# Second norm's statistics on ScalarE, norm scale and shift on GpSimd, loads reordered, last two pieces summed in fp32

**Profiler page.** The page is one execution under the profiler, slowest core; times in us unless marked ns, Lnnn a source line. Parts: engine busy times, 40 slices in busy tenths (PEclk is TensorE's granted clock), DMA queues, the critical chain, the costliest instruction groups (busy, mean ns, idle before and its releaser), DMA issues.

```text
span 123.7 us, 2421 instructions; the slowest of 8 cores (118.8 to 123.7 us)
## 1 busy us (share of the span) xinstructions
PE 103.2 (83%) x836; PEld 83.6 (68%) x836; DVE 86.8 (70%) x189; ACT 64.2 (52%) x119; POOL 61.7 (50%) x66
## 2 busy tenths in 40 slices
PE   0279947999798599949799997799999999999960
PEld 0179726998796476828678774487887878878530
DVE  5634798869977956797958189538999345976710
ACT  0744511663956584758433544648653755535410
POOL 4390007968572979464920043824691744744800
PEclk9999997569999958999855599999999999999997
DMA  3922399200184980000000000000000000110002
GB/s 92 218 68 77 106 162 157 31 0 5 42 179 135 240 307 15 0 0 5 0 0 5 0 3 0 0 0 5 0 0 0 0 0 0 39 45 5 0 0 85
DMA packets 7673, 6.27 MB, mean 51 GB/s; under 512 B 646, under 2 KB 6894, under 8 KB 7662
## 3 DMA queue, kind: packets, MB, share of 16 engines
q1 hardware_dynamic: 6911, 5.64, 18.5%
q10 hardware_dynamic: 751, 0.49, 1.8%
HBM read 3.08 MB, written 0.52 MB: 29 GB/s over the span
## 4 chain that ended last, share of the span: by engine, by line
PE 61%; DVE 13%; issue 8%; DMA 7%; ACT 4%; POOLq 1%; SPq 1%; ACTq 1%; POOL 1%; DVEq 0%
PE pv_ps L803 9%; PE exp_ps L788 5%; DMA qkv_s<-in_qkv 4%; DVE nm L620 3%; DMA qk_in<-qk_part 3%; PE score_ps L763 3%; PE acc_ps L879 3%; PE acc_ps L753 3%; PE acc_ps L881 2%; PE acc_ps L880 2%; PE pv_ps L753 2%; PE score_ps L865 2%; PE exp_ps L866 2%; PE exp_ps L865 2%; PE score_ps L866 2%
## 5 line engine op out<-in xcount | busy, mean ns | idle before, releaser
L418 POOL TENSOR_TENSOR hid_lo<-hid,hid_hi 128x512 fp32r<-128x512 f32 x17 | 21.9, 1294 | 16.5 <-ACT hid_hi L528 13.7
L302 POOL TENSOR_TENSOR kz<-qk_in,mask_s 112x1232 fp32r<-112x1232 f32 x6 | 13.5, 2260 | 12.0 <-DMA qk_in<-qk_part 10.3
L475 ACT ACTIVATE pT<-exp_ps 128x512 f32<-128x512 f32 (+1 forms) x24 | 13.6, 591 | 9.2 <-PE exp_ps L788 9.1
L788 PE MATMUL exp_ps<-qk_in,kz 112*128 112x128 f32 (+1 forms) x96 | 14.8, 298 | 0.7 <-ACT pT L475 0.7
L788 PEld LDWEIGHTS exp_ps<-qk_in,kz 112*128 112x128 f32 (+1 forms) x96 | 12.6, 200 | 3.2 <-issue 1.8
L528 ACT CAST hid_hi<-hid 128x512 fp32r<-128x512 f32 x18 | 11.1, 620 | 5.5 <-PE acc_ps L881 2.8
L591 DVE TENSOR_REDUCE mx<-score_ps 128x8 f32<-128x616 f32 x16 | 12.7, 794 | 1.8 <-PE score_ps L763 1.6
L597 DVE RECIPROCAL rden<-pv_ps 128x128 f32<-128x128 f32 x8 | 7.7, 956 | 6.3 <-PE pv_ps L803 6.3
L763 PE MATMUL score_ps<-kz,qk_in 96*128 96x308 f32 x32 | 9.1, 371 | 3.2 <-DMA qk_in<-qk_part 1.6
L399 POOL TENSOR_SCALAR ve<-mv 128x1 f32<-128x1 f32 x8 | 1.8, 219 | 19.4 <-DVE mv L616 19.4
L620 DVE SCALAR_TENSOR_TENSOR nm<-mv,rs 128x1 f32<-128x1 f32 x8 | 8.1, 1011 | 0.5 <-POOL rs L401 0.5
(11 more groups left out here) (174 smaller groups left out, 262.9 us busy)
## 6 DMA issues: line engine op xcount, KB each, us to landing
qk_in<-qk_part SPq DMA_DIRECT2D x12, 128.0 KB, 3.3
qk_in<-qk_part SPq DMA_DIRECT2D x12, 77.0 KB, 2.9
win_f<-in_win SPq DMA_DIRECT2D x2, 288.0 KB, 3.9
vin_f<-in_vin SPq DMA_DIRECT2D x2, 288.0 KB, 3.9
wout_f<-in_wout SPq DMA_DIRECT2D x2, 288.0 KB, 5.0
out<-win_f SPq DMA_DIRECT2D x2, 256.0 KB, 2.3
x_s<-in_x SPq DMA_DIRECT2D x2, 128.0 KB, 3.1
x_s<-in_x SPq DMA_DIRECT2D x1, 256.0 KB, 5.5
```

Source lines behind the costliest of these rows:

```text
L302: return eng.tensor_tensor(kz[:, n % 4, :, :].rearrange("p u (l k) -> p u l k", l=QUART), qk_in[:, j, :, 2 * TOK + KEYS * i:2 * TOK + KEYS ...
L418: pool.tensor_tensor(hid_lo[:, s, :], hid[:, s, :], hid_hi[:, s, :].bitcast(F32), ALU.subtract).then_inc(pool_lo_ok, 1)
L475: act.activation(pT[rows, n % 2, 4 * c:4 * c + 4, :], exp_bank(i)[rows, :].rearrange("p (t q) -> p t q", t=4), ACT.Exp, scale=SCALE).then_ ...
L788: last = pe.matmul(exp_bank(i)[0:w, 128 * t:128 * t + 128], kz[:, n % 4, u, TILE * b:TILE * b + w], qk_in[:, n // 2, u, TOK * (n % 2):TOK ...
```

**Old kernel.**

| | before |
|---|---|
| median of the timed runs | 126.85 us (126.75 to 126.96) |
| the profiled execution's own time | 125.51 us |
| span of its slowest core (of 118.8 to 123.7) | 123.7 us |
| TensorE matmul busy | 103.2 us (83%) |
| VectorE busy | 86.8 us (70%) |
| ScalarE busy | 64.2 us (52%) |
| GpSimd busy | 61.7 us (50%) |
| TensorE busy and granted clock, 20 to 30 us | 10.0 us, 0.66 |
| TensorE busy and granted clock, 60 to 70 us | 8.96 us, 0.55 |
| TensorE busy and granted clock, 90 to 105 us | 15.0 us, 1.00 |
| TensorE busy, 20 to 78 us | 51.5 us |
| first key projection on TensorE starts, behind the load of its weights | 6.94 us |
| one key operation on GpSimd (x6, mean) | 2.26 us |

**Task.**

```python
def layernorm(x):                       # over the 128 features, eps 1e-5
    return (x - mean(x)) / sqrt(var(x) + eps)

# x (64, 128, 128), ctx (64, 77, 128), 16 heads of 8
x = x + cross_attention(layernorm(x), ctx, w_q, b_q, w_kv, b_kv, w_out, b_out)

def ffn(x):                             # 16 experts of 64 hidden, 4 chosen
    g = sigmoid(x @ gate_w.T)
    topv, topi = top_k(g, 4)
    combine = zeros_like(g).at[rows, topi].add(topv / sum(topv))
    h = silu(x @ e_win) * (x @ e_vin) * combine     # of each expert
    routed = sum over experts of h @ e_wout
    shared = silu(x @ ws_in) * (x @ vs_in) @ ws_out # 128 hidden
    return shared + routed
x = x + ffn(layernorm(x))
```

**Patch.** The first norm's shift moves from VectorE to GpSimd. The second norm's mean and variance come from two ScalarE passes, a row sum and a row sum of squared differences; GpSimd forms scale and shift from them. The context comes in three loads in place of two, the bias of the values moves from one weight tensor to another, and the loads are issued in another order. Sixteen matmuls on zeros open TensorE's list. The second group's shared piece becomes its last. The last two pieces are multiplied in plain fp32, by tokens, with neither rounding nor remainder, into banks of their own; the sum of the other seven is added by a matmul with the identity, and the last store is in two parts. The lists of all four engines are reordered throughout; what is shown of them is the parts named here.

```diff
-TILE_OF = [SHARED] + list(range(SHARED))
+
+TILE_OF = [SHARED] + 2 * list(range(SHARED)) + [SHARED]
 PIECES = NG * HT
 HBUF, TBUF = 4, 2
+
+BY_TOKENS = (PIECES - 2, PIECES - 1)
+LAST_SUM = (HT - 1, BY_TOKENS[0] - 1)
...
-DVE_LOW = (17,)
+DVE_LOW = (14, 15)
...
+warm:0 warm:1 warm:2 warm:3 warm:4 warm:5 warm:6 warm:7 warm:8
+warm:9 turn_k:0 warm:10 warm:11 warm:12 warm:13 warm:14 warm:15 project_k:0
+project_v:0 project_v:1 turn_q:0 turn_k:1 turn_k:2 project_q:0 project_v:2 project_v:3 project_k:1
...
+down:14 down:15 down_tokens:16 down_tokens:17 turn_sum:17
...
+expo:5 sum2:0 high_q:2 maxima:2 high_k:3 square2:0 expo:6 expo:7 turned_q:3
+expo:8 maxima:3 sum2:1 high_q:3 square2:1 expo:9 expo:10 expo:11 norm2:0
+norm2:1 sum2:2 maxima:4 ffn_in:0 expo:12 expo:13 square2:2 expo:14 sum2:3
+maxima:5 square2:3 split_high:0 expo:15 expo:16 norm2:2 expo:17 norm2:3 sum2:4
...
+times_value:12 residual2:8 weigh:13 times_value:13 weigh:14 times_value:14 weigh:15 times_value:15 low:14
+low:15 weigh:16 times_value:16 times_value:17 residual2:17
...
+keys:4 minus_mean2:0 keys:5 with_bias:1 minus_mean2:1 scale2:0 keys:6 keys:7 minus_mean2:2
+ffn_in_low:0 minus_mean2:3 scale2:1 split_low:0 minus_mean2:4 split_low:1 ffn_in_low:1 minus_mean2:5 scale2:2
+split_low:2 minus_mean2:6 low:0 minus_mean2:7 scale2:3 low:1 ffn_in_low:2 ffn_in_low:3 low:2
+low:3 low:4 low:5 low:6 low:7 low:8 low:9 low:10 low:11
...
+        def tokens_bank(b):
+
+            return (pv_ps, score_ps)[b // 2][:, D * (b % 2):D * (b % 2) + D]
...
             load_x(0, 0, 2)
+            sp.dma_start(ctx_s[:, 4:, :], ctx_d[4:].rearrange("b t d -> t b d")).then_inc(ctx_in[2], 16)
             load_x(1, 2, 4)
-            load_x(2, 4, 8)
-            sp.dma_start(ctx_s[:, 4:, :], ctx_d[4:].rearrange("b t d -> t b d")).then_inc(ctx_in[1], 16)
...
             spread_keys(0)
             spread_queries(0)
-            sp.dma_start(out_w_s[:, :], out_w_d).then_inc(o_in, 16)
+            load_x(2, 4, 8)
...
-            for g in range(NG):
-                sp.wait_ge(out_ok, g + 1)
-                sp.dma_start(out_d[GROUP * g:GROUP * g + GROUP].rearrange("b t d -> t b d"),
-                             out_s[:, g, :].rearrange("t (b d) -> t b d", b=GROUP)).then_inc(stored, 16)
-            sp.wait_ge(stored, NG * 16)
+            def store(i, a, b):
+
+                g = a // GROUP
+                sp.wait_ge(out_ok, i)
+                sp.dma_start(out_d[a:b].rearrange("b t d -> t b d"),
+                             out_s[:, g, TOK * (a - GROUP * g):TOK * (b - GROUP * g)].rearrange("t (b d) -> t b d", d=D)).then_inc(stored, 16)
+
+            store(1, 0, GROUP)
+            store(2, GROUP, GROUP + 2)
+            store(3, GROUP + 2, NB)
+            sp.wait_ge(stored, 3 * 16)
...
                 pool.tensor_scalar(ve1[:, c], mv1[:, c, 1], EPS, None, ALU.add).then_inc(ve1_ok, 1)
-                wait_alone(pool, ve1_ok, j + 1)
+                pool.tensor_scalar(ng1[:, c], mv1[:, c, 0], -1.0, None, ALU.mult).then_inc(ve1_ok, 1)
+                wait_alone(pool, ve1_ok, 2 * j + 1)
                 pool.tensor_tensor(rs1[:, c], ve1[:, c], neg_half[:, :], ALU.pow).then_inc(rs1_ok, 1)
-
-            def scale2(n):
-                wait_alone(pool, mv2_ok, n + 1)
-                pool.tensor_scalar(ve2[:, n:n + 1], mv2[:, n, 1:2], EPS, None, ALU.add).then_inc(ve2_ok, 1)
-                wait_alone(pool, ve2_ok, n + 1)
-                pool.tensor_tensor(rs2[:, n:n + 1], ve2[:, n:n + 1], neg_half[:, 0:1], ALU.pow).then_inc(rs2_ok, 1)
+                pool.wait_ge(ve1_ok, 2 * j + 2)
+                pool.wait_ge(rs1_ok, j + 1)
+                pool.tensor_tensor(nm1[:, c], ng1[:, c], rs1[:, c], ALU.mult).then_inc(nm1_ok, 1)
+
+            def minus_mean2(n):
+                wait_alone(pool, sum2_ok, n + 1)
+                pool.tensor_scalar(ng2[:, n:n + 1], sum2_s[:, n:n + 1], -1.0 / D, None, ALU.mult).then_inc(ng2_ok, 1)
+
+            def scale2(j):
+                c = slice(2 * j, 2 * j + 2)
+                pool.wait_ge(sq2_ok, 2 * j + 2)
+                pool.tensor_scalar(ve2[:, c], sq2_s[:, c], 1.0 / D, EPS, ALU.mult, ALU.add).then_inc(ve2_ok, 1)
+                wait_alone(pool, ve2_ok, j + 1)
+                pool.tensor_tensor(rs2[:, c], ve2[:, c], neg_half[:, :], ALU.pow).then_inc(rs2_ok, 1)
+                pool.wait_ge(ng2_ok, 2 * j + 2)
+                pool.wait_ge(rs2_ok, j + 1)
+                pool.tensor_tensor(nm2[:, c], ng2[:, c], rs2[:, c], ALU.mult).then_inc(nm2_ok, 1)
...
-            act.dma_start(ctx_s[:, 0:4, :], ctx_d[0:4].rearrange("b t d -> t b d")).then_inc(ctx_in[0], 16)
+            act.dma_start(ctx_s[:, 0:2, :], ctx_d[0:2].rearrange("b t d -> t b d")).then_inc(ctx_in[0], 16)
             act.dma_start(qkv_s[:, :], qkv_d).then_inc(qkv_in, 16)
+            act.dma_start(ctx_s[:, 2:4, :], ctx_d[2:4].rearrange("b t d -> t b d")).then_inc(ctx_in[1], 16)
...
+            def sum2(n):
+                act.wait_ge(x2_ok, n + 1)
+                act.activation(xln2[:, n, :], x2[:, n, :], ACT.Identity, accum_out=sum2_s[:, n:n + 1]).then_inc(sum2_ok, 1)
+
+            def square2(n):
+
+                act.wait_ge(ng2_ok, n + 1)
+                act.activation(xln2[:, n, :], x2[:, n, :], ACT.Square, bias=ng2[:, n:n + 1], accum_out=sq2_s[:, n:n + 1]).then_inc(sq2_ok, 1)
+
             def norm2(n):
-                act.wait_ge(nm2_ok, n + 1)
+                act.wait_ge(nm2_ok, n // 2 + 1)
                 act.activation(xln2[:, n, :], x2[:, n, :], ACT.Identity, bias=nm2[:, n:n + 1], scale=rs2[:, n:n + 1]).then_inc(xln2_ok, 1)
...
             def group_sum(q):
                 g = q // HT
-                act.wait_ge(wout_mm, q + 1)
+                act.wait_ge(wout_mm, LAST_SUM[g] + 1)
                 nc.scalar.copy(acc_s[:, g % 2, :], acc_ps[:, :]).then_inc(acc_ok, 1)
...
-                dve.wait_ge(o_in, 16)
+                dve.wait_ge(qkv_in, 16)
...
-            def shift1(j):
-                c = slice(2 * j, 2 * j + 2)
-                wait_alone(dve, rs1_ok, j + 1)
-                dve.scalar_tensor_tensor(out=nm1[:, c], in0=mv1[:, c, 0], scalar=-1.0, in1=rs1[:, c], op0=ALU.mult, op1=ALU.mult).then_inc(nm1_ok, 1)
...
-            def stats2(n):
-                dve.wait_ge(x2_ok, n + 1)
-                dve.bn_stats(st2[:, n, :], x2[:, n, :]).then_inc(st2_ok, 1)
-
-            def mean2(n):
-                wait_alone(dve, st2_ok, n + 1)
-                dve.bn_aggr(mv2[:, n, :], st2[:, n, :]).then_inc(mv2_ok, 1)
-
-            def shift2(n):
-                wait_alone(dve, rs2_ok, n + 1)
-                dve.scalar_tensor_tensor(out=nm2[:, n:n + 1], in0=mv2[:, n, 0:1], scalar=-1.0, in1=rs2[:, n:n + 1],
-                                         op0=ALU.mult, op1=ALU.mult).then_inc(nm2_ok, 1)
...
-                dve.wait_ge(acc_turn_mm, g + 1)
-                dve.tensor_tensor(out_s[:, g, :], acc_ps[:, :], group_of(x2, g), ALU.add).then_inc(out_ok, 1)
...
+                if g == 0:
+                    dve.wait_ge(acc_turn_mm, 1)
+                    dve.tensor_tensor(out_s[:, g, :], acc_ps[:, :], group_of(x2, g), ALU.add).then_inc(out_ok, 1)
+                    return
+                for i in range(2):
+                    dve.wait_ge(acc_turn_mm, 2 + i)
+                    dve.tensor_tensor(out_s[:, g, 2 * TOK * i:2 * TOK * i + 2 * TOK], (pv_ps, score_ps)[i][:, 0:2 * D],
+                                      group_of(x2, g)[:, 2 * TOK * i:2 * TOK * i + 2 * TOK], ALU.add).then_inc(out_ok, 1)
...
+            def down_tokens(q):
+
+                s, k = q % HBUF, TILE_OF[q]
+                pe.wait_ge(hv_ok, q + 1)
+                pe.wait_ge(split_ok, 3)
+                if q == BY_TOKENS[0]:
+                    pe.wait_ge(combT_ok, NG)
+                    pe.wait_ge(gw_ok, among(q - 1, ROUTED))
+                for b in range(GROUP):
+
+                    last = pe.matmul(tokens_bank(b), hid[:, s, TOK * b:TOK * b + TOK], wout_f[:, D * k:D * k + D], start=(q == BY_TOKENS[0] and b % 2 == 0), stop=False)
+                last.then_inc(tokens_mm, 1)
 
             def turn_sum(q):
                 g = q // HT
                 pe.wait_ge(acc_ok, g + 1)
+                if g == 0:
+                    for b in range(GROUP):
+                        last = pe.transpose(acc_ps[:, D * b:D * b + D], acc_s[:, g % 2, TOK * b:TOK * b + TOK], ident_s[:, :])
+                    last.then_inc(acc_turn_mm, 1)
+                    return
+                pe.wait_ge(tokens_mm, len(BY_TOKENS))
                 for b in range(GROUP):
-                    last = pe.transpose(acc_ps[:, D * b:D * b + D], acc_s[:, g % 2, TOK * b:TOK * b + TOK], ident_s[:, :])
-                last.then_inc(acc_turn_mm, 1)
+                    last = pe.matmul(tokens_bank(b), acc_s[:, g % 2, TOK * b:TOK * b + TOK], ident_s[:, :], start=False, stop=(b % 2 == 1))
+                    if b % 2:
+                        last.then_inc(acc_turn_mm, 1)
```

(97 more changed lines are left out.)

48 lines of the change are left out of this document (7 added, 41 removed).

**Forecast.** The kernel was taken as bound by TensorE and VectorE working in turn from about 20 to 78 us, with TensorE hardly stopping from 78 to 114 us; 126.85 - 2.5 - 0.9 - 0.5 = 122.95 us, predicted 122.9, range 119.3 to 126.8.

**Outcome.** New time over old: 0.918, so faster.

The changed kernel takes 116.36 us (median of 11 runs, 115.61 to 118.31) against 126.69 us for the kernel before (median of 10 runs, 124.67 to 127.1). The ratio is 0.918, with a 95% interval of 0.914 to 0.921; by the medians 10.3 us are saved, and 8.3 us against the fastest run of the kernel before. The profiled execution took 115.5 us, with a span of 113.7 us on its slowest core. The kernel before varies more from run to run than the changed one, and most of its runs beside the experiments are over 1.5% above its fastest, which counts as slow; so its fastest run is given beside the median of all where a difference hangs on it.

What follows compares the result with a forecast made beforehand.

Steps and rivals of the forecast that it cites:

- the worth of TensorE's waits for the normalised attention output: Attention, about 20 to 78 us: moving norm work off VectorE removes 2.5 of 3.7 us of TensorE's waits.
- up to 3 us more: At 60 to 70 us: fewer gaps might prevent the clock's fall to 0.55, saving up to 3 us outside the sum.
- hold the engine for 1.0 us each: Second norm on VectorE: scale-and-shift operations take 1.0 us each, 8.1 us in all, which the change removes from VectorE.
- off the path, mostly: ScalarE, busy 52% of the span, gets sixteen row-sum passes of about 0.49 us, 7.9 us, mostly off the path.
- The strongest way to the other side: Norm 2's longer chain, queued behind 2.3 us key operations, delays feed-forward; clock falls again: 128.5 us; slower given 0.12.
- The end, 0.9 us: At the end, GpSimd's 1.66 us remainder wait and the 0.59 us sum copy leave; after added costs, 0.9 us net.
- The two remainders given to VectorE: Ahead of the last products: two remainders move to VectorE at up to 1.46 us each, counted against the end's gain.
- The start, 0.5 us by the weights' earlier landing: First key projection, waiting for loads until 6.8 us: a smaller context load ahead of the weights saves about 0.5 us.

**Why the prediction had the direction and not the size.**

Forecast were 122.9 us, 3.9 us less than before, with a range down to 119.3 us; measured 116.36 us, 10.3 us less. In the traces the attention stretch gave 9.3 us where the forecast had 2.5, the start 1.7 us where it had 0.5, the end 1.5 us where it had 0.9, and the feed-forward stretch took 2.5 us back where it had nothing.

**The main cause of the outcome** is the second norm's shift on VectorE: eight operations on 128x1 elements with two tensor operands in SBUF. On the slowest core five of the eight started beside a GpSimd operation and were held until it ended, up to 2.24 us for 0.14 us of work. Behind them stood the product that TensorE waits for, and in the gaps that followed TensorE's clock fell to half. With the form of that operation alone changed, in the same place on VectorE, the kernel before took 117.44 us in place of 127.1 (7 runs, 124.13 to 128.31): 9.7 us by the medians and 6.7 us against the fastest of them, and within 1.1 us of the changed kernel's 116.36 us. The change removes the holds in another way, by moving them to GpSimd; with both norms' shifts moved and nothing else it took 117.86 us, 8.2 us less than the median of the kernel before beside it (126.09 us) and 4.9 us less than its fastest run.

**The step that failed: the worth of TensorE's waits for the normalised attention output, taken as 2.5 of 3.7 us, with the clock that follows them counted as nothing.** The mechanism was right (3.7 us became 0.6), and the term was mis-sized: the stretch gave 9.3 us. First, it counted only the waits that the list names for that product. Between the first and the last product with the values TensorE's idle time fell by 3.9 us, from 5.7 to 1.75 us; the held shifts also stopped ScalarE, which waited 5.5 us for them with exponentials behind its norms. Second, the larger half was left out of the sum:

**The clock, "up to 3 us more", counted as nothing.** In the attention stretch 545 matmuls took 39.5 us at a mean clock of 0.85 before and 34.15 us at 0.96 after: 5.4 us, more than the 3 us named beside the sum. That this is the gaps' doing was shown: with 20 matmuls on zeros in TensorE's gaps, the kernel before kept the clock at 1.00 on all eight cores from 35 to 80 us, and took 3.0 us less by the medians (ratio 0.982, 0.976 to 0.988; its fastest run alone was as fast) though 5.4 us of matmuls were added. A fall of the clock that follows a wait is part of the price of that wait and belongs in the sum.

**The shifts "hold the engine for 1.0 us each".** The forecast read that as a cost of the operation. The spread of its durations, 0.14 to 2.24 us for 128x1, stood in the trace of the kernel before and shows that most of it is a wait for GpSimd. VectorE's total was a poor guide: its busy time fell by 12.2 us with the change, but only from 86.8 to 80.4 us with the form of the second norm's shift changed and nothing else, and that kernel came within 1.1 us of the changed one.

**ScalarE's passes "off the path, mostly".** So in the change: with the statistics put back on VectorE it took 117.72 us, 1.4 us more by the medians, which the spread of the runs (117.07 to 119.03) does not settle. But off the path only by their place: in the lists of before, with the shifts on GpSimd, the same passes brought 129.26 us in the fastest of four runs, as ScalarE waited 4.0 us for GpSimd in front of the exponentials. The strongest way to the other side named in the forecast, 128.5 us by a longer chain of norm 2 behind GpSimd's long operations, is close to what that run did; the change itself avoids it by the places in its lists (ScalarE's longest wait for that GpSimd operation is 0.6 us).

**The end, 0.9 us.** Measured 1.5 us between the traces, and with the old ending put back the changed kernel took 118.66 us, 2.3 us more by the medians. The two remainders given to VectorE took 0.69 us each (at 102.49 and 103.89 us, with GpSimd idle) where the forecast had up to 1.46 us each: the 1.46 us of before was partly hold, too, since it began at 116.27 us while GpSimd's subtractions ran until 117.18 us.

**The start, 0.5 us by the weights' earlier landing.** That step was wrong in its reason: the first key projection started at 7.35 us, later than the 6.94 us of before. The first scores still came at 16.16 in place of 17.48 us; whether the other loads, the order or the matmuls on zeros at the start did it was not tested. That this term had the right sign was luck.

**Given back:** the feed-forward stretch is 2.5 us longer, by 1.5 us more of matmuls in it and 1.0 us more of idle time, with waits of 1.0 us for ScalarE, 0.8 us for VectorE's gate operations and 0.6 us for the last attention output, where the kernel before had 0.8 and 0.7 us. Nothing in the forecast had it.

**What to carry to other kernels.**

A tiny VectorE operation with a mean far above its size may be waiting, as it was here. Look at its shortest and longest, and at what GpSimd does at its end; if it has two tensor operands in SBUF, pass one as a scalar of the partition, or move it to GpSimd, before reordering anything. Price a gap in TensorE's work with the half clock that may follow it, by the granted clock of the next windows. An operation put into an in-order engine's list makes all that stands behind it wait for its inputs: with the second norm's shift put back on VectorE, behind the place where ScalarE's norms needed it, all of the gain was gone (ratio 1.012, 0.999 to 1.024), though the shifts themselves took 2.8 us.
